# Probabilities times values one sequence at a time in 64-row groups, and an earlier start of the first mean square and keys

## The edit

There are four parts. The product of probabilities and values is now made by sequence: 64 rows high, 64 columns wide, the two sequences of a partition half in two row groups that write to two PSUM banks; it is called once for a pair of chunks, when both chunks' probabilities are out, and the zeroed blocks are gone. Its result is read back by four VectorE instructions a chunk instead of two. The probabilities are copied by one ScalarE instruction a chunk, not two. In the first norm, `mean_square(0, 0)`, `keys(0)` and what feeds them go ahead of other calls, and `keys(0)` and `mean_square(0, 1)` go ahead of the second FiLM product; `values(0)` goes ahead of its transpose. One split of a weight, `low(1, 1)`, moves behind `attended(3)`.

```diff
@@ -99,7 +99,7 @@
         v_sb = [later(3, c * TT * VC, TT, VC) for c in range(NCH)]
 
         s_sb = [later(3, NCH * TT * VC + c * TT * T, TT, T) for c in range(NCH)]
-        pt_sb = [later(3, NCH * TT * (VC + T) + c * TT * P, TT, P) for c in range(NCH)]
+        pt_sb = [later(3, NCH * TT * (VC + T) + c * TT * T, TT, T) for c in range(NCH)]
 
         cond_sb = sb("cond_sb", [B, D])
         cond_n = sb("cond_n", [B, D])
@@ -188,7 +188,8 @@
 
 
         BANK = 512
-        ps_c = [ctx.enter_context(nc.psum_tensor(f"ps_c{c}", [P, BANK], F32)) for c in range(NCH)]
+        ps_chunks = ctx.enter_context(nc.psum_tensor("ps_c", [P, NCH, BANK], F32))
+        ps_c = [ps_chunks[:, c, :] for c in range(NCH)]
         ps_q = [ctx.enter_context(nc.psum_tensor(f"ps_q{n}", [P, BANK], F32)) for n in range(UR)]
 
         def half(ps, n):
@@ -207,6 +208,12 @@
         film_rows_ps = [ps[:, 0:P] for ps in (ps_q[1], ps_c[NCH - 1])]
         film_turned_ps = [ps[:, P:2 * P] for ps in (ps_q[1], ps_c[NCH - 1])]
         film_ps = [ps.rearrange("p (w k b) -> p w k b", w=2, k=KT) for ps in film_turned_ps]
+
+        def attended_ps(c, k, j):
+
+            at = (c % PC) * C + k * P + j * T
+            return ps_chunks[:, PC * (c // PC):PC * (c // PC + 1), at:at + T]
+
         v_ps = [[ps_q[2 * (c % 2) + j][:, 0:VC] for j in range(TT)] for c in range(NCH)]
 
         mlp_sum = [[ps_c[PC * p + d] for d in range(KT)] for p in range(NP)]
@@ -247,7 +254,6 @@
         bias_rows_out = sem("bias_rows_out")
         bias_turned = sem("bias_turned")
         fused_step = sem("fused_step")
-        pt_cleared = sem("pt_cleared")
         film_mm = [sem(f"film{f}_mm") for f in range(2)]
         film_rows_out = [sem(f"film{f}_rows_out") for f in range(2)]
         film_turned = [sem(f"film{f}_turned") for f in range(2)]
@@ -386,14 +392,11 @@
                 if f == 0:
                     pool.wait_ge(x1_done, c + 1)
                 else:
-                    pool.wait_ge(x2_done, KT * (c + 1))
+                    pool.wait_ge(x2_done, KT * TT * (c + 1))
                 pool.wait_ge(film_done[f], 2 * KT)
                 to = (h1, h2)[f][c]
                 pool.tensor_tensor(per_seq(to), per_seq(x1[c]), of_film(f, 0, c), ALU.mult).then_inc(gain_done[f], 1)
 
-            pool.wait_ge(factor_mm, 4)
-            for c in range(NCH):
-                pool.memset(pt_sb[c][:, :, :], 0.0).then_inc(pt_cleared, 1)
             for f in range(2):
                 for c in range(NCH):
                     gain(f, c)
@@ -442,7 +445,7 @@
                 if n == 0:
                     act.wait_ge(x1_done, c + 1)
                 else:
-                    act.wait_ge(x2_done, KT * (c + 1))
+                    act.wait_ge(x2_done, KT * TT * (c + 1))
                 if c >= 2:
                     act.wait_ge(row_done[n], c - 1)
                 act.activation(flat(sq[n][c % 2][:, :, :]), flat(x1[c]), ACT.Square).then_inc(sq_done[n], 1)
@@ -479,10 +482,7 @@
 
             def probs_evacuate(c):
                 act.wait_ge(pt_turned, c + 1)
-                act.wait_ge(pt_cleared, NCH)
-                for w in SEQS:
-                    act.activation(pt_sb[c][w, :, w], ps_c[c][w, 0:TT * T].rearrange("p (j q) -> p j q", j=TT),
-                                   ACT.Copy).then_inc(pt_out, 1)
+                act.activation(flat(pt_sb[c]), ps_c[c][:, 0:TT * T], ACT.Copy).then_inc(pt_out, 1)
 
             def high(n, i):
 
@@ -514,8 +514,8 @@
             ordered_evacuate(1)
             square(0, 0)
             g_evacuate()
+            inv_rms(0, 0)
             square(0, 1)
-            inv_rms(0, 0)
             vp_evacuate()
             square(0, 2)
             inv_rms(0, 1)
@@ -694,12 +694,14 @@
 
             def attended(c):
 
-                dve.wait_ge(att_mm, c + 1)
+                dve.wait_ge(att_mm, PC * (c // PC + 1))
                 dve.wait_ge(gain_done[0], c + 1)
                 dve.wait_ge(sq_done[0], c + 1)
                 for k in range(KT):
-                    dve.scalar_tensor_tensor(x1[c][:, k, :], half(ps_c[c], k), att_bias[:, k:k + 1],
-                                             x1[c][:, k, :], ALU.add, ALU.add).then_inc(x2_done, 1)
+                    for j in range(TT):
+                        x1_j = x1[c][:, k, j * P:(j + 1) * P].rearrange("p (w q) -> p w q", q=T)
+                        dve.scalar_tensor_tensor(x1_j, attended_ps(c, k, j), att_bias[:, k:k + 1], x1_j, ALU.add,
+                                                 ALU.add).then_inc(x2_done, 1)
 
             def split_gelu(n):
                 if MLP[n][0] == 1:
@@ -733,12 +735,12 @@
             mixed(1)
             mixed(2)
             mixed(3)
+            norm_film(0, 0)
             square_sum(0, 1)
             bias_evacuate()
-            norm_film(0, 0)
+            square_sum(0, 2)
+            bias_vectors()
             film_evacuate(1)
-            bias_vectors()
-            square_sum(0, 2)
             low(0, 0)
             norm_film(0, 1)
             low(0, 1)
@@ -768,10 +770,10 @@
             normalize(3)
             norm_film(1, 1)
             low_h2(0)
-            low(1, 1)
             low_h2(1)
             attended(2)
             attended(3)
+            low(1, 1)
             square_sum(1, 2)
             low(1, 2)
             split_gelu(0)
@@ -983,13 +985,18 @@
                         last = pe.matmul(ps_c[c][w, j * T:(j + 1) * T], s_sb[c][w, j, :], ident[w, w], start=True, stop=True)
                 last.then_inc(pt_turned, 1)
 
-            def attend(c):
-                pe.wait_ge(pt_out, len(SEQS) * (c + 1))
-                for d in range(KT):
-                    for j in range(TT):
-                        last = pe.matmul(ps_c[c][:, d * C + j * P:d * C + (j + 1) * P], v_sb[c][:, j, d * P:(d + 1) * P],
-                                         pt_sb[c][:, j, :], start=True, stop=True)
-                last.then_inc(att_mm, 1)
+            def attend(p):
+
+                pe.wait_ge(pt_out, PC * (p + 1))
+                for i in range(PC):
+                    for d in range(KT):
+                        for j in range(TT):
+                            for n, w in enumerate(SEQS):
+                                c = PC * p + i
+                                at = i * C + d * P + j * T
+                                last = pe.matmul(ps_c[PC * p + n][:, at:at + T], v_sb[c][w, j, d * P:(d + 1) * P],
+                                                 pt_sb[c][w, j, :], start=True, stop=True)
+                    last.then_inc(att_mm, 1)
 
             def up(n):
                 p, j = MLP[n]
@@ -1058,16 +1065,16 @@
             from_rank(1)
             film_transpose(0)
             score_weights()
+            mean_square(0, 0)
             value_weights()
-            mean_square(0, 0)
             bias_products()
+            keys(0)
+            mean_square(0, 1)
+            bias_transpose()
             film_products(1)
-            bias_transpose()
-            mean_square(0, 1)
-            keys(0)
             mean_square(0, 2)
+            values(0)
             film_transpose(1)
-            values(0)
             keys(1)
             score_products(0)
             values(1)
@@ -1079,7 +1086,6 @@
             probs_transpose(1)
             score_products(2)
             attend(0)
-            attend(1)
             keys(3)
             values(3)
             mean_square(1, 0)
@@ -1087,8 +1093,7 @@
             probs_transpose(2)
             mean_square(1, 1)
             probs_transpose(3)
-            attend(2)
-            attend(3)
+            attend(1)
             for n in range(0, 4):
                 up(n)
             up(4)
```

## The program it belongs to

```python
# a conditioned low-rank mixer, then one transformer block; x is [16, 64, 256] on each core
a1, bb1, a2, bb2 = split(gelu(layernorm(cond) @ W1 + b1) @ W2 + b2)     # rank 8, per batch entry
x = x + ((gelu((x @ a1) @ bb1.T)) @ a2) @ bb2.T
h = rmsnorm(x) * (1 + scale1) + shift1          # scale and shift from cond @ film1_w + film1_b
Q, K, V = h @ q_w + q_b, h @ k_w + k_b, h @ v_w + v_b
attn = softmax(Q @ K.T / 16)                    # within one sequence of 64 tokens
x = x + (attn @ V) @ proj_w + proj_b
h = rmsnorm(x) * (1 + scale2) + shift2
x = x + gelu(h @ mlp_w1 + mlp_b1) @ mlp_w2 + mlp_b2
```

## Baseline

| what | value |
|---|---|
| time, median of 3 runs | 127.69 us (127.67 to 127.78) |
| the profiled execution's own time | 128.06 us |
| span of its slowest core, core 5 | 126.3 us |
| spans of the 8 cores | 121.7 to 126.3 us |
| TensorE busy | 109.0 us, 86% of the span |
| TensorE weight load busy | 77.6 us |
| VectorE, ScalarE busy | 57.3 us, 57.9 us |
| mean granted TensorE clock of core 5 | 0.973 of full speed |

### Its profile

How to read it: one execution, slowest core, us unless ns; L and a number is a source line. 1 busy time by engine, 2 the same in 40 slices (tenths; PEclk the granted TensorE clock), 3 DMA queues, 4 the chain that set the end, 5 groups by cost and what they waited for, 6 DMA issues and landing times.

```text
span 126.3 us, 1855 instructions; the slowest of 8 cores (121.7 to 126.3 us)
## 1 busy us (share of the span) xinstructions
PE 109.0 (86%) x686; PEld 77.6 (61%) x686; DVE 57.3 (45%) x135; ACT 57.9 (46%) x124; POOL 11.9 (9%) x26
## 2 busy tenths in 40 slices
PE   0498679789979949999999759999999999999990
PEld 0473133134427718877788448888888888888860
DVE  1620011000115855968657697193884328333452
ACT  4520000025613457597776878699994222223200
POOL 6000000000030940000007003300000000000000
PEclk9999999999999996899999995999999999999999
DMA  1898999999999940000000000000000004000004
GB/s 39 203 298 275 343 354 319 341 359 357 315 352 340 344 191 13 3 5 3 0 0 0 5 0 0 0 0 0 0 0 0 5 0 166 0 0 0 3 0 166
DMA packets 4088, 15.15 MB, mean 120 GB/s; under 512 B 472, under 2 KB 488, under 8 KB 3696
## 3 DMA queue, kind: packets, MB, share of 16 engines
q1 hardware_dynamic: 4080, 15.04, 36.0%
HBM read 13.99 MB, written 1.05 MB: 119 GB/s over the span
## 4 chain that ended last, share of the span: by engine, by line
PE 57%; DMA 30%; SPq 5%; DVE 4%; issue 1%; ACT 0%
DMA film_raw<-film 17%; DMA stream<-cond_w 13%; PE ps_c L949 7%; PE ps_q L801 6%; PE ps_q L800 6%; PE ps_q L802 6%; PE ps_q L965 6%; PE ps_c L802 6%; PE ps_c L801 6%; PE ps_c L800 6%; PE ps_c L990 3%; SPq L347 3%; PE ps_c L942 2%; PE ps_c L975 2%; DVE gz L720 1%
## 5 line engine op out<-in xcount | busy, mean ns | idle before, releaser
L503 ACT ACTIVATE x_sb<-ps_q,head_sb 128x512 f32<-128x512 f32 x16 | 11.1, 695 | 17.0 <-PE ps_q L802 17.0
L873 PE MATMUL ps_q<-stream,hid 128*32 128x256 f32 x128 | 13.9, 550 | 2.5 <-DMA stream<-cond_w 2.4
L800 PE MATMUL ps_q<-h_hi,w_hi 128*128 128x512 f32 x32 | 13.0, 407 | 0.0
L711 DVE TENSOR_TENSOR gelu_lo<-x_sb,gelu_hi 128x512 fp32r<-128x512 f32 x16 | 11.0, 691 | 4.3 <-ACT x_sb L503 3.1
L801 PE MATMUL ps_q<-h_hi,w_lo 128*128 128x512 f32 x32 | 12.7, 397 | 0.0
L802 PE MATMUL ps_q<-h_lo,w_hi 128*128 128x512 f32 x32 | 12.6, 393 | 0.0
L801 PE MATMUL ps_c<-gelu_hi,w_lo 128*128 128x512 f32 x32 | 12.5, 389 | 0.0
L802 PE MATMUL ps_c<-gelu_lo,w_hi 128*128 128x512 f32 x32 | 12.5, 389 | 0.0
L800 PE MATMUL ps_c<-gelu_hi,w_hi 128*128 128x512 f32 x32 | 12.4, 389 | 0.0
L392 POOL TENSOR_TENSOR stream<-stream,film_sb 128x512 f32<-128x512 f32 x8 | 8.7, 1103 | 33.5 <-DVE stream L701 30.2
L873 PEld LDWEIGHTS ps_q<-stream,hid 128*32 128x32 f32 x128 | 3.7, 135 | 10.8 <-DMA stream<-cond_w 6.9
(11 more groups left out here) (122 smaller groups left out, 172.1 us busy)
## 6 DMA issues: line engine op xcount, KB each, us to landing
stream<-cond_w SPq DMA_DIRECT2D x16, 512.0 KB, 17.1
stream<-mlp_w SPq DMA_DIRECT2D x2, 1024.0 KB, 22.2
x_sb<-x_t SPq DMA_DIRECT2D x1, 1024.0 KB, 13.1
film_raw<-film SPq DMA_DIRECT2D x2, 512.0 KB, 19.9
out_t<-gz SPq DMA_DIRECT2D x4, 256.0 KB, 2.1
qk_sb<-qk_t SPq DMA_DIRECT2D x1, 512.0 KB, 19.1
vp_in_sb<-v_t_proj SPq DMA_DIRECT2D x1, 512.0 KB, 19.3
head_sb<-cond_head SPq DMA_DIRECT2D x1, 306.0 KB, 3.3
```

The source lines that it names most:

```text
L503: act.activation(gelu_f[:, n % UR, :], u_slot[n % UR][:, :], ACT.Gelu, bias=cols["mlp_b1"][:, j:j + 1]).then_inc(gelu_done, 1)
L711: dve.tensor_tensor(gelu_lo[:, n % UR, :], gelu_f[:, n % UR, :], f32(gelu_hi[:, n % UR, :]), ALU.subtract).then_inc(gelu_lo_done, 1)
L800: pe.matmul(outp, w_hi, r_hi, start=start, stop=False)
L873: last = pe.matmul(factor_ps[m][32 * g:32 * g + 32, :], hid[:, k, odd, :], w2c_sb(m)[:, k, odd, g, :], start=False, stop=ends)
```

## Expected

TensorE was taken to bound the kernel where the change acts, but for two waits (second FiLM weights, chunk 3's probabilities). Sum: 127.7 - 3.0 - 0.1 + 0.8 = 125.4 us; forecast 125.3, range 124.0 to 127.1.

## Timing with the edit

Slower: a run takes 2.5% more time than it did.

The kernel after took 130.73 us (median of four executions, 130.29 to 131.91) and the kernel before, beside it, 127.73 us (median of four, 127.67 to 139.07); the ratio is 1.0251, 95% interval 1.0164 to 1.0338. It is slower by 2.5%, outside the range of the prediction and on the other side.

What follows compares the result with a forecast made beforehand.

Steps and rivals of the forecast that it cites:

- 3.0 us from the first norm: First norm: keys(0) and the mean square of chunk 1 fill the FiLM-weight wait, so keys(1) starts 3.0 us earlier.
- The norm of chunk 0: First norm: VectorE can finish the normalized chunk 0 near 44.6 us, letting keys(0) run from about 44.7 at full clock.
- the mean square of chunk 1: First norm, TensorE: done at 46.5 us in place of 47.55, beside keys(0) in the wait for the second FiLM weights.
- The chain behind it: Mean square to norm of chunk 1 takes 4.15 us as before, so keys(1) starts at about 50.7 us.
- The pair of chunks 2 and 3: Second pair of products: both chunks wait for the last probabilities; 32 matmuls likely at half clock, about 3.2 us.
- The idle time and the clock together: Second pair: its 32 matmuls at half clock behind longer idle time take 1.1 us more than chunk 3's old 8.
- faster feed-forward matmuls: Behind the second pair: faster feed-forward matmuls give back 0.3 us of the 1.1 us lost.
- The first pair: First pair of products: 32 narrow matmuls take 1.3 to 1.9 us against the old 1.9, worth 0.1 us.
- The feared case: Both pairs: 64-row groups don't overlap, pairs cost 1.9 and 4.9 us more, about 131 us; chance of slower 0.09.
- The reading back: Reading back the products on VectorE: longer by some 0.3 us a chunk, but off the path.

## Afterwards

### Why the prediction was wrong

**The main cause.** The kernel became 2.5% slower because the products of chunks 2 and 3 now both wait for the last probabilities. TensorE idles 1.71 us in front of them, shortly behind another wait of 1.51 us, and runs them and the first feed-forward matmuls at the half clock: from the transposes of chunk 3 to the feed-forward block 5.71 us in place of 4.30, and 49.87 in place of 48.67 us from there to the end, 2.6 us together (means of 8 cores). With seven useless matmuls in that idle time the ratio to the kernel before fell from 1.0251 to 1.0021 (0.9959 to 1.0084). The new products alone, with the old order of the first norm, gave 1.0196 (1.0071 to 1.0321).

The first part, 1.4 us, is the wait's: the old products with the joint wait alone took 5.93 us in that stretch. The second part, 1.2 us, is not the wait's alone: with the old products behind the joint wait, the feed-forward block took 47.90 and 48.95 us on the two cores that kept the full clock later, no more than before. The longer block came only with the idle time and the new products together, and why is open.

**The step that failed first: 3.0 us from the first norm.** The prediction took the start of the keys of chunk 1, `keys(1)`, from 53.70 to 50.7 us. It read that from the one core shown, core 5, on which TensorE waited 1.85 us for the second FiLM weights and then ran `keys(0)` at half clock; score weights to keys(1) took 13.94 us there. The other seven cores of the same execution ran keys(0) at full clock and took 11.37 to 12.12 us, though five of them waited 0.39 to 1.55 us for the same weights. The new order takes 11.88 to 11.97 on seven of eight cores and 12.78 on one. So it does remove that loss, as forecast, but to the other cores it costs up to 0.6 us; in the mean it came to 12.05 against 11.91 us. Nor did the slowest core gain: two cores of before without that wait, 3 and 7, were within 1 us of core 5.

**Inside that step two terms were off.** The norm of chunk 0 was to be ready 4.8 us behind the start of the score weights (44.6 less 39.76) and was ready after 5.7 (47.79 less 42.13): its last VectorE step took 1.42 us in place of 0.69, while GpSimd multiplied the next chunks, and keys(0) waited 0.66 us for it. And the mean square of chunk 1 now stands behind keys(0), 7.6 us behind the start of the score weights in after, where the prediction had 6.7 (46.5 less 39.76). On the four cores of the kernel before that took 11.37 to 11.42 us to keys(1) it came 6.23 to 6.95 us behind; this is where the new order loses its 0.6 us. The chain behind it was right: mean square to keys(1), 4.27 us against the forecast 4.2.

**The pair of chunks 2 and 3: its wait and clock right, what follows wrong.** The prediction named one wait here, for the last probabilities. TensorE also waits 1.51 us ahead of the transposes of chunk 3, in both kernels, so the joint wait of 1.71 us adds to idle time that was there. The pair was said to run at half clock in 3.2 us; it took 3.43 to 3.68. The idle time and the clock together were put at 1.1 us and came to 1.41. The sum then let faster feed-forward matmuls give back 0.3 us. That failed: the half level went on through 6 to 12 of them (0 to 10 in the kernel before), and the block took 1.20 us longer. The prediction had 0.8 us net for what measured 2.6.

**The clock.** That idle time brings the lower level here and its absence keeps the full one is shown by three kernels with useless matmuls in it (the kernel after, the same with the old order of the first norm, and the kernel before): the feed-forward block took 47.91 to 48.14 us on all their 24 cores, and 47.96 to 50.59 on the 16 of before and after. How long the lower level lasts does not follow from the idle time alone: four cores of the kernel before with the same three waits (1.51, 0.34 and 0.59 to 0.64 us) had 2 to 10 slow feed-forward matmuls. The Trainium skill, "TensorE: Matmul & The Clock Gate", section "What's actually happening", has it that "the default state is throttled, and activity releases the throttle"; the trace agrees, with a clock of 0.50 behind the idle time and 1.00 where it was filled.

**The first pair: no gain.** The new products were to save 0.1 us there. From the first of them to the call behind them it took 1.93 us (64.73 to 66.66, core 5) where the old ones took 1.88 (64.35 to 66.23), and that call, the keys of chunk 3, took 0.1 us more. The feared case, 64-row groups that don't overlap, did not come: made 128 rows high (so that each sums over two sequences and the result is not the attention), the 32 of the second pair took 6.78 to 7.09 us at half clock, against 3.43 to 3.68.

**Not tried:** the new products with a wait for each chunk. The products of chunk 2 would then write to a bank that still holds the transposed probabilities of chunk 3, for ScalarE to read. The copy of the probabilities by one instruction, the missing zeroed blocks and the moved split were not run by themselves; together with the new products, the old order and the idle time filled they gave a ratio of 0.9883 (0.9774 to 0.9991), so none of them is a large cost.

**The reading back was rightly left out:** for two chunks eight instructions took 2.16 us where four took 1.77, 0.2 us a chunk where 0.3 was forecast, and with the idle time filled the feed-forward block takes 48.03 us with them and 47.97 with the old ones.

**Not explained:** the cores of the profiled execution reached the score weights 1.0 us later than those of before, ahead of every changed TensorE call. On core 5 part of it is a stretch at half clock: the last matmuls of the mixer took 2.09 us in place of 1.15. The seven profiles of the other kernels lie between 0.6 us below and 0.3 us above the kernel before there.

### What to carry to other kernels

A wait's price is its length and what the clock does behind it: before joining two waits into one, look at the granted clock of the slice behind them, and if it already dips, expect it to dip longer. Price a stall from all cores of a profile, not from the slowest: here one core of eight had the loss that the reordering was forecast to remove, and three of 40 in the five profiles with the old order (13.94 to 14.42 us to keys(1), where the others took 11.18 to 12.39). Where a wait can't be shortened, useless matmuls in it can be worth their place: here three kernels filled like this had the full clock behind it on every core.

### What the runs showed of the hardware

- Row groups overlap: 32 fp32 matmuls 64 rows high and 64 columns wide, alternating between two groups and two banks, took 2.00 us at full clock and 3.43 to 3.68 at half, and 6.78 to 7.09 at half with 128 rows. At full clock one of them lasted 275 ns and one of the old, full-height ones 281, but they start 0.06 and 0.12 us apart. This is what the Trainium skill, "TensorE: Matmul & The Clock Gate", section "The mechanism", says of tiles in different row groups.
- The half clock outlasts the idle time ahead of it: on core 5 of the kernel after, with 3.45 us of narrow products behind the idle time it went on for 3.6 us of dense feed-forward matmuls.
- A third level, 0.81, set in between 82 and 86 us and held to the end of the feed-forward block on six cores of the kernel with the joint wait, and in one profile of the new products alone on two; the profiles of before and after, with the same feed-forward matmuls, show it nowhere. The Trainium skill, same page, section "Seeing it yourself", puts a whole die at 13/16 once three of its cores run dense matmuls. The level agrees, the condition does not: all eight cores ran them in all nine profiles, seven of the nine show 1.00 on every core from 90 to 118 us, and cores 4 and 5 of the kernel with the joint wait stayed at 1.00 while 6 and 7, of the same die, stood at 0.81.
- Beside GpSimd's multiplications one of VectorE's additions in SBUF, 128 x 512, took 1.42 us in place of 0.69, and GpSimd's four multiplications 5.16 in place of 4.36; the VectorE multiplication ahead of it, also beside them, took its usual 0.69 on this core.
